# Supports ahead of the flag, deferred scales, and low parts of the adjacency by a product with minus identity in a graph layer

### What does this kernel compute?

```python
N, D, G = 1024, 512, 512                       # 33,792 edges, sorted by dst
batch0 = jnp.zeros((1024,), jnp.int32)         # handed in as graph_ids
h = jnp.maximum(_layernorm(x, axis=-1), 0.0)
def gcn(h, W, b, act):
    support = h @ W
    msg = adj_vals[:, None] * support[src]
    agg = jax.ops.segment_sum(msg, dst, num_segments=N)
    return act(agg + b)
h = gcn(h, W0, b0, relu)
h = gcn(h, W1, b1, lambda x: x)
pooled = segment_sum(h, graph_ids) / counts    # all nodes are in graph 0
g = sigmoid(pooled)[graph_ids]
z = relu(g @ gW1 + gb1); z = relu(z @ gW2 + gb2); z = relu(z @ gW3 + gb3)
out = x + z + (g @ gWs + gbs)
```

### What was edited?

- x tiles 0 and 1 and W0 (in two halves) are loaded ahead of the weights and of the rest of x; b0 is loaded onto all partitions. VectorE takes the statistics of tiles 0 to 5, ScalarE the sums of tiles 6 and 7 and the mean of 0 and 1. GpSimd does no low parts of W0 any more.
- h0 is relu(x - mean); the factor 1/std is applied when the support is copied out. The adjacency is copied out unscaled, and the factor `w_unscale` is applied when h1 is copied out.
- Supports 0 to 5 and parts of 6 stand ahead of the flag; supports 6 and 7 are completed behind it.
- The bias product is replaced by a ScalarE copy of b0, times `w_scale`, into the bank (`seed`).
- ScalarE's copy out of the high parts now has the column sums with it (8 copies of 128 x 128 per node tile). TensorE multiplies the high part by minus identity into the same bank (`take_high`), and ScalarE copies what is left as the low part, for all 16 half tiles (SUB = 8).

```diff
+    SUB = 8
...
+            sp.dma_start(xn[:, 0:2, :], xv[:, 0:2, :]).then_inc(s_x[0], 16)
+            sp.dma_start(w_sb["W0"][:, 0:2, :], wv[:, 0:2, :]).then_inc(s_w0, 16)
+            sp.dma_start(w_sb["W0"][:, 2:4, :], wv[:, 2:4, :]).then_inc(s_w0b, 16)
             sp.dma_start(w_flat[:, :], ...).then_inc(s_wf, 16)
+            for m in range(2, MT, 2):
+            sp.dma_start(b0_sb[:, :], b0.rearrange("(a d) -> a d", a=1).broadcast_to([P, D])).then_inc(s_b0, 16)
...
+            aggregates(0)
+            v.tensor_scalar(ntn[:, 0, 0:2], mv[:, 0:2, 1], EPS, None, ALU.add).then_inc(s_var, 1)
+            weight_tops()
+            statistics(2)
+            statistics(3)
+            means(2)
+            h0t_low(0)
+            for f in range(FT):
+                w0_low(f)
+            h0t_low(1)
+            inverse_root(0)
+            statistics(4)
+            statistics(5)
+            means(4)
+            sup_low(0)
+            h0t_low(2)
+            weight_scale()
+            edge_sources()
+            sup_low(1)
+            h0t_low(3)
+            edge_destinations()
+            edge_weights()
...
+            range_check()
+            inverse_root(1)
+            h0t_low(4)
+            sup_low(2)
             dve.wait_ge(s_okcnt, 2)
             v.tensor_scalar(flag[:, :], ps_a[:, 1, 1, 0:1], float(P), None, ALU.is_ge).then_inc(s_flag, 1)
...
                 onehot_lo(0, 0, False)
-                sup_low(0)
-                factors(0)
-                h0t_low(2)
...
                 sup_low(3)
                 h0t_low(5)
+                onehot_lo(1, 1, False)
+                factors(0)
+                sup_low(4)
+                h0t_low(6)
+                weighted(0, 0)
+                h0t_low(7)
+                sup_low(5)
                 weighted(1, 1)
                 onehot_lo(2, 0, True)
+                sup_low(6)
                 weighted(2, 0)
                 onehot_lo(3, 1, True)
+                sup_low(7)
                 weighted(3, 1)
                 factors(1)
-                at_low(1, 0, 1)
...
+                for i in range(2, NG):
                     for b in range(2):
                         onehot_lo(2 * i + b, b, True)
                         weighted(2 * i + b, b)
+                    if i > SUB:
...
-            a.activation(h0[:, m % 2, :], xn[:, m, :], ACT.Relu, bias=negm[:, m:m + 1], scale=rstd[:, m:m + 1])
+            a.activation(h0[:, m % 2, :], xn[:, m, :], ACT.Relu, bias=negm[:, m:m + 1]).then_inc(s_h0, 1)
-            a.activation(sup_hi[:, m, :], ps_g[:, m % 2, :], ACT.Copy).then_inc(s_suphi, 1)
+            a.activation(sup_hi[:, m, :], ps_g[:, m % 2, :], ACT.Copy, scale=rstd[:, m:m + 1]).then_inc(s_suphi, 1)
+            def at_high(i, par, reused=True):
+                act.wait_ge(s_built, 2 * i + 2)
+                if reused:
+                    act.wait_ge(s_agg, i - 1)
                 for s in range(MT):
-                    a.activation(c_junk[:, s, :].rearrange("p (b d) -> p b d", b=2),
+                    a.activation(at_hi[:, par, s, :].rearrange("p (b d) -> p b d", b=2),
                                  ps_a[:, par].rearrange("p b (s d) -> p b s d", s=MT)[:, :, s],
                                  ACT.Copy, accum_out=c_part[:, bass.ds(i, 1), s]).then_inc(s_c, 1)
+            def at_low(h, par, b):
+                act.wait_ge(s_taken, h + 1)
+                a.activation(at_lo[:, par, :, b * HD:(b + 1) * HD],
+                             ps_a[:, par, b, :].rearrange("p (s d) -> p s d", s=MT), ACT.Copy).then_inc(s_atlo_act, 1)
+            def seed(i, par, first=False):
+                if first:
+                    act.wait_ge(s_suplo, MT - 1 + par)
+                else:
+                    act.wait_ge(s_h1, i - 1)
+                a.activation(ps_g[:, par, :], b0_sb[:, :], ACT.Copy, scale=w_scale[:, :]).then_inc(s_seed, 1)
...
+                at_high(0, 0, False)
+                seed(0, 0, True)
                 sup_high(7)
+                for b in range(2):
+                    at_low(b, 0, b)
+                seed(1, 1, True)
+                for i in range(1, NG):
+                    if i >= 2:
+                        h1_out(i - 2, i % 2)
+                        seed(i, i % 2)
+                    at_high(i, i % 2, i >= 2)
+                    if i < SUB:
+                        for b in range(2):
+                            at_low(2 * i + b, i % 2, b)
...
+            def take_high(h):
+                b, par = h % 2, h // 2 % 2
+                pe.wait_ge(s_c, MT * (h // 2 + 1))
+                mm(ps_a[:, par, b, :].rearrange("p (s d) -> p s d", s=MT), neg_r[:, :],
+                   at_hi[:, par, :, b * HD:(b + 1) * HD], start=False, stop=True,
+                   skip_group_check=True).then_inc(s_taken, 1)
             def aggregate(i, par):
-                pe.wait_ge(s_atlo, 2 * i + 2)
+                pe.wait_ge(s_seed, i + 1)
-                mm(o, ones_r[:, :], b0_r[:, :], start=True, stop=False)
...
+            support_high(0)
+            support_high(1)
+            support_low(0)
+            support_last(0)
+            transpose_h0(2)
+            support_low(1)
+            support_last(1)
+            transpose_h0(3)
+            transpose_edges(S_LO)
+            transpose_edges(S_HI)
+            support(2)
...
+            support(5)
+            transpose_h0(7)
+            support_high(6)
+            support_low(6)
             pe.wait_ge(s_flag, 1)
             order_reg = pe.value_load(flag[0:1, 0:1], min_val=0, max_val=1)
             with pe.If(order_reg == 1):
                 pe.wait_ge(s_pairs, 9)
                 build(0)
+                support_last(6)
                 build(1)
                 support(7)
+                take_high(0)
+                take_high(1)
                 build(2)
                 first_bias()
                 build(3)
                 pe.wait_ge(s_suplo, MT)
                 for i in range(NG):
+                    pe.wait_ge(s_atlo_act, 2 * i + 2)
+                    aggregate(i, i % 2)
+                    if i + 1 < SUB:
+                        take_high(2 * i + 2)
+                        take_high(2 * i + 3)
                     if i + 2 < NG:
                         build(2 * i + 4)
                         build(2 * i + 5)
```

More of the change, by code:

```diff
@@ L203, in gnn_block @@
-        s_sums, s_var, s_std, s_rstd, s_h0, s_h0tp, s_h0thi, s_h0tlo = (sem(k) for k in (
-            "s_sums", "s_var", "s_std", "s_rstd", "s_h0", "s_h0tp", "s_h0thi", "s_h0tlo"))
+        s_onehot, s_wk, s_built, s_taken, s_atlo, s_atlo_act, s_c = (sem(k) for k in (
+            "s_onehot", "s_wk", "s_built", "s_taken", "s_atlo", "s_atlo_act", "s_c"))
+        s_sums, s_var, s_std, s_rstd, s_mean, s_h0, s_h0tp, s_h0thi, s_h0tlo = (sem(k) for k in (
+            "s_sums", "s_var", "s_std", "s_rstd", "s_mean", "s_h0", "s_h0tp", "s_h0thi", "s_h0tlo"))
@@ L325, in _, with aggregates @@
                                 blk2[:, a].unsqueeze(2).broadcast_to([P, NB, P // 2, 2]), op).then_inc(s_below, 1)
[L327 to L348, removed]
             def statistics(m):
-                for t in (m, m + 1):
-                    dve.wait_ge(s_x[m // 2], 16)
-                    mark(v.bn_stats(stats[:, t, :], xn[:, t, :]))
+                dve.wait_ge(s_x[m // 2], 16)
+                mark(v.bn_stats(stats[:, m, :], xn[:, m, :]))
+            def aggregates(m):
                 dve.wait_ge(s_v, chain[0])
@@ L357, in statistics, with means @@
                     mark(v.bn_aggr(mv[:, t, :], stats[:, t, :]))
+                dve.wait_ge(s_v, chain[0])
+            def means(m):
+                aggregates(m)
+                v.tensor_scalar(negm[:, m:m + 2], mv[:, m:m + 2, 0], -1.0, None, ALU.mult).then_inc(s_mean, 1)
             def w0_low(f):
@@ L394, in _ @@
[L394 to L407, removed]
@@ L425, in _ @@
[L425 to L433 removed]
+                v.tensor_tensor(rstd[:, t], rstd[:, t], ntn[:, 1, t], ALU.mult).then_inc(s_rstd, 1)
@@ new lines, in weight_tops, with weight_scale @@
+            def weight_tops():
+                dve.wait_ge(s_wf, 16)
+                link(v.tensor_reduce(w_top[:, 0:1], w_flat[:, :], AX_X, ALU.max, apply_absolute_value=True))
+                dve.wait_ge(s_ident, 5)
+                v.tensor_scalar(w_diag[:, :], ident[:, :], w_top[:, 0:1], None, ALU.mult).then_inc(s_diag, 1)
+            def weight_scale():
+                dve.wait_ge(s_wrep, 1)
+                link(v.tensor_reduce(w_top[:, 1:2], ps_a[:, 1, 1, 0:P], AX_X, ALU.max))
+                link(v.tensor_scalar(w_top[:, 2:3], w_top[:, 1:2], TINY, None, ALU.max))
+                link(v.tensor_scalar(w_top[:, 3:4].bitcast(I32), w_top[:, 2:3].bitcast(I32), 0x7F800000, None,
+                                     ALU.bitwise_and))
+                link(v.tensor_scalar(w_unscale[:, :], w_top[:, 3:4], 1.0 / TOP, None, ALU.mult))
+                v.reciprocal(w_scale[:, :], w_unscale[:, :]).then_inc(s_wrep, 1)
```

(179 more changed lines are left out.)

234 lines of the change are left out of this document (61 added, 173 removed).

### What does the profiler show before the change?

One profiled execution on the slowest core, in us unless ns is written; L12 is line 12 of the kernel. 1 busy time (PEld: TensorE's weight loads), 2 busy tenths in 40 slices (PEclk: granted clock), 3 DMA queues, 4 the chain that ended last, 5 costly groups with the idle time before them and its releaser, 6 DMA issues.

```text
span 137.6 us, 3391 instructions
## 1 busy us (share of the span) xinstructions
PE 112.6 (82%) x1379; PEld 91.1 (66%) x1379; DVE 106.3 (77%) x198; ACT 62.5 (45%) x217; POOL 10.8 (8%) x33
## 2 busy tenths in 40 slices
PE   0325699428999999999999999999999999999400
PEld 0214378316898888888879888888888888667300
DVE  1979997778478799998999999999996438412491
ACT  4469935990553323657219046280553766100000
POOL 7438700000000000000000000000000000000000
PEclk9999999995599999999999999999999999999985
DMA  3998359970000000270000000000000000000087
GB/s 99 356 396 271 86 187 344 402 292 5 0 0 0 0 5 0 19 291 5 0 0 5 0 5 0 0 10 0 5 0 0 5 2 5 5 5 0 7 324 286
DMA packets 6066, 11.76 MB, mean 85 GB/s; under 512 B 392, under 2 KB 776, under 8 KB 6047
## 3 DMA queue, kind: packets, MB, share of 16 engines
q1 hardware_dynamic: 5854, 10.91, 22.7%
q0 software_dynamic: 192, 0.59, 1.3%
HBM read 9.40 MB, written 2.10 MB: 84 GB/s over the span
## 4 chain that ended last, share of the span: by engine, by line
PE 70%; DVE 15%; ACT 6%; DMA 3%; issue 2%; SPq 1%; DVEq 0%; ACTq 0%
PE ps_a L866 14%; PE ps_g L828 13%; PE ps_g L879 11%; PE ps_g L880 11%; PE ps_g L878 11%; DVE xn L625 3%; DMA xn<-in_x_dram 3%; PE ps_m L975 2%; DVE w_lo L361 2%; PE ps_g L876 2%; DVE stats L354 2%; PE ps_m L821 2%; DVE h0t_lo L368 1%; ACT sup_hi L703 1%; ACT h L640 1%
## 5 line engine op out<-in xcount | busy, mean ns | idle before, releaser
L440 DVE TENSOR_TENSOR oh_lo<-iota,pairs 128x3072 f16<-128x3072 f16 x16 | 28.0, 1751 | 2.3 <-PE ps_a L866 1.3
L681 ACT ACTIVATE c_junk<-ps_a 128x128 f16<-128x128 f32 x64 | 16.6, 291 | 27.2 <-DVE at_lo L497 27.2
L879 PE MATMUL ps_g<-sup_lo,at_hi 128*128 128x512 f32 x64 | 25.3, 396 | 0.0
L880 PE MATMUL ps_g<-sup_hi,at_lo 128*128 128x512 f32 x64 | 25.3, 396 | 0.0
L878 PE MATMUL ps_g<-sup_hi,at_hi 128*128 128x512 f32 x64 | 25.3, 396 | 0.0
L866 PEld LDWEIGHTS ps_a<-words,oh_lo 128*128 128x128 f16 x768 | 20.6, 96 | 2.1 <-issue 2.1
L866 PE MATMUL ps_a<-words,oh_lo 128*128 128x48 f16 (+1 forms) x768 | 21.4, 184 | 0.0
L485 DVE TENSOR_TENSOR words<-oh_se,w_de 128x1536 f16<-128x1536 f16 x16 | 15.2, 949 | 0.0
L681 ACT ACTIVATION_READ_ACCUMULATOR c_junk<-ps_a 128x1 f32 x64 | 14.3, 224 | 0.0
L828 PE MATMUL ps_g<-w_hi,h0t_lo 128*128 128x512 f32 x32 | 10.6, 460 | 4.1 <-DVE h0t_lo L368 4.1
L880 PEld LDWEIGHTS ps_g<-sup_hi,at_lo 128*128 128x128 f32 x64 | 12.0, 188 | 2.9
(11 more groups left out here) (152 smaller groups left out, 144.1 us busy)
## 6 DMA issues: line engine op xcount, KB each, us to landing
w_gW<-in_L_gnn_gW_dram SPq DMA_DIRECT2D x3, 1024.0 KB, 5.5
xn<-in_x_dram SPq DMA_DIRECT2D x4, 512.0 KB, 4.4
w_W<-in_L_gnn_W_dram SPq DMA_DIRECT2D x2, 1024.0 KB, 6.9
out_dram<-xn SPq DMA_DIRECT2D x8, 256.0 KB, 2.4
w_W<-in_L_gnn_gWs_dram SPq DMA_DIRECT2D x1, 1024.0 KB, 12.9
dst_flat<-in_dst_dram SPq DMA_DIRECT2D x1, 132.0 KB, 2.2
w_flat<-in_edge_weight_dram SPq DMA_DIRECT2D x1, 132.0 KB, 2.2
src_flat<-in_src_dram SPq DMA_DIRECT2D x1, 132.0 KB, 2.1
```

The lines of the kernel that those rows point to most:

```text
L440: v.tensor_tensor(oh_lo[:, b].rearrange("p c (k two) -> p c k two", two=2), in_pairs(iota_16[:, :]).broadcast_to([P, HC, P // 2, 2]), cols ...
L681: a.activation(c_junk[:, s, :].rearrange("p (b d) -> p b d", b=2), ps_a[:, par].rearrange("p b (s d) -> p b s d", s=MT)[:, :, s], ACT.Copy ...
L879: mm(o, at_hi[:, par, s, :], sup_lo[:, s, :], start=False, stop=False)
L880: last = mm(o, at_lo[:, par, s, :], sup_hi[:, s, :], start=False, stop=s == MT - 1)
```

### How long did it take before?

| | us |
|---|---|
| median of three runs (lowest, highest) | 138.98 (138.31, 139.39) |
| the profiled execution's own time, its span | 139.38, 137.6 |
| TensorE matmul / VectorE / ScalarE / GpSimd busy over the span | 112.6 / 106.3 / 62.5 / 10.8 |
| VectorE busy in the stretches 0:10, 10:20, 20:25, 25:30 | 6.13, 9.76, 3.35, 3.60 |
| TensorE matmul busy in the same stretches | 1.88, 6.98, 4.28, 2.48 |
| VectorE, one `weighted`: its two parts | 0.95 + 0.42 |
| VectorE, one low part of a support (L491) / of h0 (L368) | 0.69 / 0.68 |
| chain of waits, where VectorE stops and TensorE takes over | 31.5 |
| chain of waits, end of the last aggregation | 119.5 |

### Faster or slower?

Change in run time: -3.2%.

The changed kernel takes 134.75 us (133.52 to 135.23, 4 runs) where the kernel before takes 139.19 us (138.31 to 139.82, 4 runs): the ratio is 0.9681, 95% interval 0.9633 to 0.9729. The profiled execution took 134.73 us with a span of 132.9. In that span busy are TensorE 112.3 us, VectorE 96.0, ScalarE 64.8, GpSimd 7.2. A few executions fall into a slower state; the ratios leave them out, the medians do not.

What follows compares the result with a forecast made beforehand. TensorE was taken to bound the kernel before from 31.5 us on. A gain of 5.6 us, less 2.3 lost in the aggregations, nets 3.3; slippage takes 0.5 back, giving 136.2 us, range 132.5 to 139.7.

Steps and rivals of the forecast that it cites:

- slippage: In the first third: some slippage there was to take 0.5 us back from the net gain of 3.3 us.
- The last build ends near 51.7 us: VectorE before the first aggregation: 20.4 us of work from near 30 us ends near 51.7 us, a gain of 5.6 us.
- Some 4 us stay idle: its one-hots begin near 30 us: VectorE's first stretch: 22.8 us busy, about 6.6 added, 3.2 removed, some 4 us idle, so one-hots begin near 30 us.
- Late because supports 2 to 7 wait for the flag: Kernel before: first aggregation starts late, at 57.3 us, because supports 2 to 7 wait for the flag, at granted clock 0.54.
- VectorE sets the start of the first aggregation: With supports 0 to 5 and two thirds of 6 ahead of the flag, VectorE, not TensorE, sets aggregation 0's start.
- The aggregations lose 2.3 us: Aggregations on TensorE: bias products save 2.6 us, fourteen minus-identity products cost 3.3, a wait before aggregation 7 costs 1.6.
- ScalarE stays hidden: In the aggregations: ScalarE's 6.8 us of work fits an 8.6 us period, so it stays hidden except at the end.
- The way to the other side: TensorE at about half clock for much of 12 to 50 us, giving 141.5 us; slower by over 1%: chance 0.13.

### Why was the prediction right in its sum, and where its terms were off?

**The main cause of the outcome.** The kernel is 4.4 us faster because the first aggregation starts 7.5 us earlier (49.82 against 57.30), and this gain is larger than the 2.4 us that the aggregations lose. The earlier start needs the early h0: with h0 of the first two tiles made to wait for 1/std again, the changed kernel takes 139.41 us and has nothing left of its gain. Its first aggregation then starts 4.7 us later, at 54.49; the other 2.8 us of the earlier start remain and just pay for the 2.4 lost behind. The early h0 is not enough: put alone into the kernel before, it gives 139.28 against 139.05 us. There VectorE reaches the low part of h0 at 16.4 us, behind statistics; in the changed kernel it does at 11.3. The two runs together show that early h0 pays only with the rest of the rebuilt first third. Of that rest, W0 loaded late costs 1.0 us by the medians. Neither the order of VectorE's work nor the supports' place ahead of the flag was put back alone, so their shares are argued from the traces and not shown.

**The sum.** Forecast were a first aggregation 5.6 us earlier, 2.3 us lost behind it, 0.5 for slippage, and 136.2 us; measured were 7.5, 2.4, a rest of the span 0.34 longer, and 134.75 us. The two halves of the account held, a gain in the first third and a smaller loss behind it, with the gain as the mis-sized term; several steps within them did not, as told below.

**"The last build ends near 51.7 us": 49.8.** The prediction let VectorE's one-hots begin near 30 us and added up durations to 20.4 us. They began at 29.33, and the work took 19.0 us (to 48.30), because the rows of VectorE overlap: an instruction starts before the one ahead of it ends by its recorded duration. The timeline of the kernel after shows it (start us, us):

```profile
32.26 1.75 DVE L405 TENSOR_TENSOR oh_lo<-iota,pairs 128x3072 f16<-128x3072 f16 x1
33.93 0.68 DVE L423 TENSOR_TENSOR oh_se<-iota_s,pairs 128x1024 f16<-128x1024 f16 x1
34.53 0.42 DVE L423 TENSOR_TENSOR oh_sl<-iota_s,pairs 128x512 f16<-128x512 f16 x1
34.87 0.35 DVE L426 TENSOR_TENSOR oh_de<-iota_d,pairs 128x384 f16<-128x384 f16 x1
```

From start to start the first takes 1.67, not 1.75, and each small one loses the same 0.08; over 28 instructions that is about 2 us. The half microsecond for slippage was not needed either.

**"Some 4 us stay idle: its one-hots begin near 30 us": near in the number, in part by luck.** The prediction filled VectorE's first 30 us with 26.2 us of work and took the start of the one-hots from that; VectorE was busy 23.65 us of them and idle 6.35. Before the one-hots it waited 0.96 us for ScalarE's copy of h0 of tile 4, which had waited for TensorE's transposes (25.78 in the chain), and then 1.03 us, most of it in VectorE's sequencer, where it reads the flag and branches. So the start of the one-hots is passed on from TensorE and ScalarE, and with h0 of the first two tiles 4.02 us later it came 4.67 us later (34.00 in place of 29.33). Had VectorE's sum of work alone set it, the idle time would have taken up a part of that delay.

**"Late because supports 2 to 7 wait for the flag": the wrong reason.** The trace of the kernel before shows no wait of TensorE for the flag: VectorE had written it by 23.65 us, while TensorE was busy with support 1 until 24.28. TensorE waited 4.9 us for ScalarE's h0 and 4.1 for VectorE's low part of h0. The 3.0 us wait at 28.5 was for that low part, which stood on VectorE behind the one-hot and the first factors (and these waited 1.3 us for ScalarE's `pairs`). The chain of the kernel before (start us, us, what):

```profile
28.50 0.69 DVE oh_se L458
...
30.87 0.61 DVE h0t_lo L368
31.52 3.78 PE ps_g L828 x8
```

The granted clock of 0.54 came behind this wait, too: the first products of support 2, at 27.34, still ran at full clock. The wrong reason misled the reading of what the change would bring, though not its direction.

**"VectorE sets the start of the first aggregation": right, by a thin margin.** The chain is VectorE's from 26.9 to 48.3 us with short exceptions. With most of the low parts of five supports left out (one run), the start came only 0.46 us earlier, and then TensorE's own supports were on the chain.

**"The aggregations lose 2.3 us": 2.44, by other parts.** Not each of the eight took 8.41 us before, as the prediction says, but the first six; the last two, without builds, took 5.9 each. Each of the first six takes 8.61 us in place of 8.41, which makes 1.2; the seventh takes 7.10 (101.50 to 108.60) in place of 5.88, which makes 1.2. The bias product saved 0.23 each and not its 0.32, because the first product behind the builds now takes 0.33, whichever it is; eight of them give 1.9 and not 2.6. The pairs with minus identity cost 0.46. The wait before the last aggregation was 0.95 us beside its two products, not 1.6: ScalarE's copies without a scale take 0.59 and not 0.74, their rows overlap, and the first starts behind the first of the two products. That the low parts by product are a loss is shown from both sides: the whole second half (these products, ScalarE's low parts, the seeds and the column sums in the high copies) alone on the kernel before costs 2.15 us (141.09 against 138.94), and with VectorE taking the low parts again, the seeds kept, the changed kernel gains 2.0 us (132.72). The seeds in place of the bias products are a gain: with them and VectorE's low parts the aggregations take 61.30 us, 0.9 less than before the change.

**"ScalarE stays hidden": right, with room.** 6.8 us per aggregation were forecast. An accumulating copy and its read take 0.25 us from start to start and not the 0.292 + 0.224 of their rows, so it is 4.5 us: 8 x 0.25, 1.1 for the two low parts, 0.69 each for seed and output.

**The way to the other side** was TensorE at half speed for much of 12 to 50 us. By the rows, half speed was granted only for part of 20 to 25 us (0.66 on the mean), and full speed from 25 us on. Eight products between 10.6 and 14.1 us also took 0.43 us each in place of 0.23, in a row that reads 1.00; what held them is open. The sixteen products that begin there took 5.48 us in the changed kernel, and 5.89, 6.33 and 6.37 with h0 late, with less work on VectorE later on, and with W0 late.

**The rest of the span** is 0.34 us longer. A group of eight products just behind the last aggregation, which read its output, takes 0.73 against 0.41 before; they took 0.43 with VectorE taking the low parts, but also 0.43 with the whole second half alone on the kernel before. Why is open.

### What carries over to other kernels?

A delay at the first work of the bounding engine went through to the end whole, 4.02 us of later h0 becoming 4.67: ask which scale can be applied behind the product instead of ahead of it. But undo and do such a step alone: it was necessary here and worth nothing alone, as VectorE, next in line, reached its part at 16.4 us as before. Moving work off an engine that is 97% busy (VectorE from 60 to 80 us) was worth nothing while another engine set the pace, and it cost what the pacing engine had to do for it, 0.46 us of products per aggregation and a wait at the end, where no builds cover the copies. Recorded durations on VectorE and ScalarE add up to more than the time they take (21.1 us of rows in 19.0 us): sum from start to start.

### What did the runs show of the hardware?

- Two subtractions of W0 on VectorE took 1.18 and 1.77 us while GpSimd did the same kind of work (1.27 and 1.72), and 0.68 each in the changed kernel, where GpSimd does none. With the second half of the change alone, one took 1.77 beside GpSimd and the other 0.66. The Trainium skill, page "SBUF — State Buffer", section "Who interferes with whom", says that a VectorE instruction with two SBUF inputs contends with a GpSimd instruction that reads SBUF; these rows agree. All four low parts of W0 on VectorE took 2.5 us, less than the 2.9 us of two beside GpSimd.
- ScalarE's copy of 128 x 512 out of PSUM took 0.59 us plain (the low parts) and 0.74 with a per-partition scale (the high parts of before); the supports' copy went from 0.61 to 0.68, the output's from 0.63 to 0.69 when they got a scale.
- In the changed kernel the first eight support products took 0.43 us each (10.62 to 14.09) at a granted clock that the row gives as 1.00, and the next ones 0.23; four took 1.86 us (21.57 to 23.43) where the row gives 0.50.
- Durations of neighbouring rows overlap: 0.08 us for each VectorE instruction, and half of the 0.52 us of an accumulating copy with its read.
